# The wait for a ring slot placed at the last gather of the pair ahead

**Profile.** One profiled execution on the slowest core, in us unless ns is written; L12 is line 12 of the kernel. 1 busy time (PEld: TensorE's weight loads), 2 busy tenths in 40 slices (PEclk: granted clock), 3 DMA queues, 4 the chain that ended last, 5 costly groups with the idle time before them and its releaser, 6 DMA issues.

```text
span 963.8 us, 16556 instructions
## 1 busy us (share of the span) xinstructions
PE 777.4 (81%) x4672; PEld 315.4 (33%) x4672; DVE 653.9 (68%) x601; ACT 645.2 (67%) x5196; POOL 485.1 (50%) x518
## 2 busy tenths in 40 slices
PE   0488947679388778999954668789969999999999
PEld 0244524345243222333311222233323333333333
DVE  0376946678366656798953648568857799988970
ACT  0286956847336651789945339559939789999961
POOL 7555555555555555555565555555565555530000
PEclk9988978889797899899987879889979999999999
DMA  9411111111121111110120111111112111100000
GB/s 337 134 30 32 32 31 22 30 32 32 21 44 20 43 20 43 20 43 20 22 43 20 42 20 44 20 20 21 42 20 42 22 43 22 42 15 0 23 2 0
DMA packets 34645, 36.41 MB, mean 38 GB/s; under 512 B 18676, under 2 KB 20980, under 8 KB 34424
## 3 DMA queue, kind: packets, MB, share of 16 engines
q0 software_dynamic: 16384, 16.81, 9.0%
q1 hardware_dynamic: 18168, 18.53, 6.6%
HBM read 26.91 MB, written 0.01 MB: 28 GB/s over the span
## 4 chain that ended last, share of the span: by engine, by line
PE 46%; POOL 23%; DMA 18%; issue 11%; DVE 2%; DVEq 0%; ACT 0%; POOLq 0%
POOL rows L386 15%; DMA rows<-tbl_dram,idx 13%; PE y_ps L508 12%; PE y_ps L486 12%; PE sum_ps L522 9%; POOL kept_rows L386 7%; DMA kept_rows<-tbl_dram,idx 5%; PE layer_ps L538 3%; PE y_ps L501 2%; PE y_ps L444 2%; PE layer_ps L541 2%; PE y_ps L555 1%; DVE products L731 1%; PE y_ps L489 1%; PE y_ps L564 1%
## 5 line engine op out<-in xcount | busy, mean ns | idle before, releaser
L648 ACT ACTIVATE batch_products<-batch_products 128x64 f32<-128x64 f32 x2576 | 615.4, 241 | 196.2 <-DVE batch_products L742 196.2
L386 POOL DMA_INDIRECT rows<-tbl_dram,idx x384 | 363.2, 946 | 283.0 <-DMA rows<-tbl_dram,idx 111.0
L648 ACT ACTIVATION_READ_ACCUMULATOR batch_products<-batch_products 128x1 f32 x2576 | 484.2, 188 | 0.0
L731 DVE TENSOR_TENSOR products<-y_ps,xt 128x1024 f32<-128x1024 f32 (+1 forms) x224 | 255.6, 1198 | 59.9 <-PE y_ps L487 50.6
L742 DVE TENSOR_TENSOR batch_products<-y_ps,kept_rows 128x1024 f32<-128x1024 f32 x192 | 225.7, 1218 | 33.7 <-PE y_ps L510 27.8
L508 PE MATMUL y_ps<-kernel_sb,xt 64*128 64x512 f32 x384 | 211.2, 683 | 3.4 <-DVE xt L754 1.6
L510 PE MATMUL y_ps<-kernel_sb,xt 64*128 64x512 f32 x384 | 211.1, 683 | 0.0
L486 PE MATMUL y_ps<-xt,kernel_sb 64*128 64x512 f32 (+1 forms) x448 | 208.4, 600 | 0.3 <-DVE products L731 0.3
L487 PE MATMUL y_ps<-xt,kernel_sb 64*128 64x512 f32 (+1 forms) x448 | 208.4, 600 | 0.0
L386 POOL DMA_INDIRECT kept_rows<-tbl_dram,idx x128 | 121.2, 947 | 89.1 <-DMA kept_rows<-tbl_dram,idx 37.6
L522 PE MATMUL sum_ps<-products,selector 128*32 128x512 f32 (+1 forms) x1520 | 160.0, 534 | 4.2 <-ACT z_sb L618 1.7
(11 more groups left out here) (54 smaller groups left out, 440.2 us busy)
## 6 DMA issues: line engine op xcount, KB each, us to landing
kernel_sb<-pair_kernel_dram SPq DMA_DIRECT2D x15, 512.0 KB, 10.8
rows<-tbl_dram,idx POOLq DMA_INDIRECT x384, 2.4
special<-xt SPq DMA_DIRECT2D x48, 128.0 KB
kept_rows<-tbl_dram,idx POOLq DMA_INDIRECT x128, 2.4
special<-xt SPq DMA_DIRECT2D x32, 64.0 KB
w_sb<-w_dram SPq DMA_DIRECT2D x1, 1024.0 KB, 17.9
w_sb<-w_dram SPq DMA_DIRECT2D x1, 512.0 KB, 17.8
kernel_sb<-pair_kernel_dram SPq DMA_DIRECT2D x1, 256.0 KB, 2.8
```

Source lines behind the costliest of these rows:

```text
L386: pool.indirect_dma_start(rows_of(g, q, t)[:, h, :], None, tables[j], bass.IndirectOffsetOnAxis(ap=idx[:, n, j:j + 1], axis=0)).then_inc(l ...
L648: last = nc.scalar.activation(product, product, ACT.Copy, accum_out=batch_sums(unit)[:, column:column + 1])
L731: nc.vector.tensor_tensor(into[:, :, 0:size], y[:, :, 0:size], by, ALU.mult).then_inc(unit_done, 1)
```

**Old kernel.**

- Time, median of 3 runs: 966.99 us (965.43 to 970.3)
- The profiled execution's own time: 965.58 us
- Its span: 963.8 us
- TensorE busy: 777.4 us (81%)
- VectorE busy: 653.9 us (68%)
- ScalarE busy: 645.2 us (67%)
- GpSimd busy: 485.1 us (50%)
- Mean granted clock of TensorE: 0.915 of full
- Chain that ended last, by engine: TensorE 46%, GpSimd 23%, DMA 18%, issue 11%

**Reference program.**

```python
e = jnp.stack([tbl_0[ids[:, 0]], ..., tbl_31[ids[:, 31]]], axis=1)      # 2048 x 32 x 64
p, q = e[:, row_idx, :], e[:, col_idx, :]                               # 496 pairs of fields
z = jnp.einsum('bpe,fpe,bpf->bp', p, kernel, q)
h = jnp.concatenate([z, dense_ctx], axis=1)
h = jnp.maximum(h @ W_top1 + b_top1, 0.0)
h = jnp.maximum(h @ W_top2 + b_top2, 0.0)
return h @ W_top3
```

**Patch.** The wait for the next pair's slot stands ahead of the last gather of the second field of the pair before it, in place of the first gather of the pair itself. The wait for kept rows stands once per segment (pair 0), since pairs 0 to 3 wait for the same count.

```diff
+            def pair_behind(g, q):
+                return (g, q + 1) if q + 1 < PAIRS else (g + 1, 0)
+
+            def wait_for_slot(g, q):
+                if g == len(SEGMENTS):
+                    return
+                c, ahead = chunk(g), first_of(chunk(g)) - 1
+                if q == 0 and c >= 2:
+                    pool.wait_ge(unit_done, max(UNIT_OF[unit] for unit in BATCH if chunk(unit[1]) == c - 2) + 1)
+                elif q >= KEPT + ROW_RING:
+                    pool.wait_ge(unit_ready, TURN_OF[g, q - ROW_RING] + 1)
+                elif q >= KEPT and c:
+                    pool.wait_ge(unit_ready, TURN_OF[ahead, q - ROW_RING + PAIRS - KEPT] + 1)
...
                 for q in range(PAIRS):
-                    if q < KEPT and c >= 2:
-                        pool.wait_ge(unit_done, max(UNIT_OF[unit] for unit in BATCH if chunk(unit[1]) == c - 2) + 1)
-                    elif q >= KEPT + ROW_RING:
-                        pool.wait_ge(unit_ready, TURN_OF[g, q - ROW_RING] + 1)
-                    elif q >= KEPT and c:
-                        pool.wait_ge(unit_ready, TURN_OF[before, q - ROW_RING + PAIRS - KEPT] + 1)
                     for h in range(2):
                         j = 2 * q + h
                         if (g, q, h) in LANDED_FIRST:
...
                         for t in tiles(g):
                             n = c * TILES + t
+                            if h == 1 and t == tiles(g)[-1]:
+                                wait_for_slot(*pair_behind(g, q))
                             pool.indirect_dma_start(rows_of(g, q, t)[:, h, :], None, tables[j],
```

More of the change, by code:

```diff
@@ L365, in _ @@
                                     pattern=[[-1, P]], channel_multiplier=1).then_inc(identity_made, 1)
+            def pair_behind(g, q):
[10 more added lines that the diff above has]
+                    pool.wait_ge(unit_ready, TURN_OF[ahead, q - ROW_RING + PAIRS - KEPT] + 1)
             for g in range(len(SEGMENTS)):
-                c, before = chunk(g), first_of(chunk(g)) - 1
+                c = chunk(g)
                 if g == 0:
```

**Forecast.** Gathers were taken to bound the kernel up to about 711 us, TensorE afterwards. 49 pairs x 0.54 = 26 us, of which 25 kept: 967 - 25 = 942 us, range 933 to 960 us.

**Outcome.** New time over old: 0.9733, so faster.

| | before | after |
|---|---|---|
| Time, median of 8 runs | 967.1 us (965.43 to 970.32) | 941.59 us (940.58 to 943.66) |
| Ratio to before | | 0.9733 (95%: 0.9717 to 0.9749) |
| Span of the profiled execution | 963.8 us | 939.0 us |
| Mean granted clock of TensorE | 0.915 | 0.927 |
| Instructions | 16556 | 16496 |

The account below looks back on a forecast made before the run.

Parts of the forecast that it names:

- the gathers set the pace up to about 711 us: Whole kernel: gathers set the pace to about 711 us, then TensorE, busy for all 145.00 us of 715 to 860 us.
- a second wait at 0.54 us: Ahead of a pair's first gather on GpSimd: a second wait, even long met, costs 2.23 - 1.69 = 0.54 us.
- 49 such pairs: Pairs with a slot wait up to chunk 3, pair 4, the last TensorE waits for: 49 x 0.54 = 26 us earlier.
- the slots themselves did not hold the gathers: Chunk 1, pair 0: its second wait, for indices landed hundreds of microseconds earlier, also has 2.23 us, so no occupied slot.
- cost nothing on a gather that had none: Last gather of the pair before: it takes over the slot's wait, has one wait at most, and loses 0 us.
- the rule of the number of waits: Ahead of a gather: any second wait costs 0.54 us, even when it is long met.
- a slot that comes free too late for the gather that now waits for it: Last gather of a pair held back, up to 3.2 us per pair, ten such pairs: 999 us; slower given 0.04.
- the 0.54 us paid at the new place: Last gather of the pair before: the moved wait costs 0.54 us there too, time stays 967 us; same given 0.10.

**Why the prediction was right.**

The main cause: in the kernel before, the wait for the landing of the field ahead stood on an instruction of its own ahead of 60 pairs' first gathers, because the slot's wait was written first and took the place on the gather. A gather behind such an instruction starts 0.76 us after the landing, a gather that carries the landing's wait itself 0.26 us after it, and the fields follow one another in series. With the slot's wait written elsewhere, the landing's wait rides on the gather. The number that shows it: with nothing but the order of the two waits swapped, at the old place, the kernel takes 943.31 us against 971.03 us on the same chip, 0.9711 of before; the change itself took 941.59 us against 967.1 us, 0.9733.

The prediction, point by point:

- It said that the gathers set the pace up to about 711 us, and TensorE the rest. That held: TensorE's last stop for gathered rows moved from 710.87 to 687.08 us, 23.8 us, and the span shrank by 24.8 us, from 963.8 to 939.0 us; from 715 to 860 us TensorE is busy for all 145.00 us before and after.
- It priced a second wait at 0.54 us, from the idle time ahead of a pair's first gather with two waits, 2.23 us, and with one, 1.69 us. The price held: the idle time ahead of the gathers fell by 30.0 us for 60 pairs, 0.50 us each; a long-met wait put ahead of the landing's wait at every field raised that of the changed kernel by 66.5 us for 121 fields, 0.55 us each.
- It counted 49 such pairs up to the last one that TensorE waits for, 49 x 0.54 = 26 us, kept 25, and forecast 942 us. Measured were 25.5 us and 941.59 us. With the 0.50 us that the idle time shows, 49 pairs give 24.5 us.
- It said that the slots themselves did not hold the gathers, because a wait for indices that had landed long before had the same 2.23 us. That held: with such a long-met wait put back ahead of the landing, and the slot's wait left at its new place, the kernel took 971.01 us, all of the time before (971.03 us on that chip). The slots had been free for at least 13 us when the gathers before the change started.
- It expected the slot's wait to cost nothing on a gather that had none. The last gather of a pair has 0.30 us ahead of it with that wait, as the gathers without one.
- One step was too broad: "a second wait costs 0.54 us". The second wait costs that only when the one that ends last is the one that stands alone. With the slot's wait alone and the landing on the gather, the program has the same 60 wait instructions, and the time is 943.31 us: a wait that is met while the transfer is still in flight costs nothing that can be seen here, though it has an instruction of its own. So the time came out for a reason other than the one given, and in that the forecast had luck: both rows of 2.23 us that the price was read from had the landing's wait standing alone, and the change ends that together with the second wait, so that the rule of the number of waits and that of their order both give 942 us.
- The ways in which it might have been slower or the same, a slot that comes free too late for the gather that now waits for it, or the 0.54 us paid at the new place, did not come about. A slot was free at least 9.8 us before the gather that now waits for it, and that gather has 0.30 to 0.31 us ahead of it at all 54 places.

The trace takes the half microsecond apart up to a point. In the kernel before, the wait instruction starts 0.02 us after the landing and the gather 0.74 us after that; with the order of the two lines swapped, the slot's wait instructions end 5.3 to 8.3 us ahead of their gathers, more than 5 us before the landing, and the gather follows the landing by 0.26 us. The Trainium skill has a picture that would fit (Perfetto Trace Analysis, Sequencer-only Instruction (DRAIN, etc) and DMA Instruction — SWDGE (GPSIMD)): a sequencer-only instruction with a wait keeps the sequencer from fetching the next one until the wait is met, while a gather is decoded and pushed into a queue before its own wait. By that, the gather's decoding would follow the landing in the first case and hide behind it in the second. The times above agree with that; what fills the 0.74 us behind the wait instruction, no run here shows.

**What to carry to other kernels.**

When a gather on GpSimd has two waits, see which of them the program puts on an instruction of its own: the one that is met last should ride on the gather itself. For other instructions and engines no run here shows it. Here that is a matter of the order in which two lines are written, and the same gain as moving the wait came from swapping them. It pays where starts follow one another in series, each behind the landing of the one ahead, as in this chain of gathers: half a microsecond, 49 times, came back almost whole. In the profile it shows as two like instructions with different idle time ahead of them, 2.23 and 1.69 us here, and as wait instructions listed under the line of the landing's wait.

**What the runs showed of the hardware.**

A gather on GpSimd starts 0.26 us after the landing that it waits for when it carries that wait itself, and 0.76 us after it when the wait stands on an instruction of its own. So a wait that had been met since the first 3 us of the program, for the first indices, costs 0.50 to 0.55 us when it pushes the landing's wait off the gather, while a slot's wait that stands alone, with the slot free at least 12 us before the gather starts, costs nothing that can be seen: the price goes with the place of the last-met wait, not with the number of waits. The releaser that the profile names ahead of a gather can mislead in this. In the kernel before, the profile put these waits down to TensorE's transposes (us in total, times, longest):

```profile
POOL rows L386 <- PE y_ps L444: 44.9, 20, 2.6
```

After the change none of them is left, though no slot had held the gathers: each slot had been free for at least 13 us.
